# Perceiver block on one Trainium2 core: a scaling in halves, a product split in two, and a stage's first work done in the stage before it

## The chip, the cores and the metric

The kernel runs on one core of a Trainium2 chip. A core has TensorE (PE, matrix products and transposes into PSUM), VectorE (DVE), ScalarE (ACT), GpSimd (POOL) and SyncE (SP, which here only issues DMAs), each with its own queue of instructions; they meet through semaphores. The metric is the device time of one execution in microseconds.

## The reference

128 sequences of 32 tokens of width 256, each with a context of 257 rows, go through three residual steps. Everything is computed in float32.

```python
x = x + xattn(layernorm(x), ctx, ctx, W_Q, W_K, W_V, W_O)       # 16 heads of 64, softmax over 257 context rows
x = x + attn(layernorm(x), Wq, bq, Wk, bk, Wv, bv, Wf, bf)      # 16 heads of 16 over 32 tokens, ALiBi, half forward, half backward
x = x + ffn(layernorm(x), w_router, w_gate, w_up, w_down)       # 32 experts, one for each token, at most 160 tokens an expert

# xattn
q, k, v = Q @ W_Q, K @ W_K, V @ W_V                             # a head each
attn = softmax((q @ k.T) / sqrt(64));  return concat(attn @ v) @ W_O
# ffn
top1 = argmax(softmax(x @ w_router));  pos = place of the token among those of its expert
y = (silu(x @ w_gate) * (x @ w_up)) @ w_down                    # for pos < 160, else nothing
return x + y * gate
```

## The kernel before, in words

Four stages follow each other, and all engines meet between them (each is a block of its own; nothing of the next one starts before the last instruction of every engine in this one): a short preparation, cross attention (`cross_attention`), self attention with the routing (`self_attention`), and the experts (`experts`).

Cross attention takes the 128 sequences in 16 groups of 8 (`G`, `GB`). The groups 0 to 14 are a loop on each engine, the last one is written out behind it. Keys and values are never made: the queries are multiplied by the key weights (`qu`), scored against the context itself (`scores`), and the mixed context (`attend`, into `u`) is multiplied by the value weights (`head_values`). To keep precision, an operand of a product is split into a high and a low part, and three products are added (`PASSES`); ACT takes the high part, DVE the low one.

A batch is one sequence: 16 heads by 32 tokens, 512 rows of scores in four tiles `r` (`RT`). DVE takes the maximum of a tile (`maxs`), ACT the exponential with its sum (`exps`), and that empties one of the two PSUM banks of scores. After the fourth, DVE inverts the sums (`invert`), POOL multiplies the probabilities by them (`scale`, L371; in the last batch of a group DVE does it), PE turns them (`turn_p`, L689) in two halves `c` of the context, and `attend` follows. PE's order in `batches` is: two score tiles of batch b, turning of batch b - 1, the other two score tiles, `attend` of batch b - 1. POOL also subtracts the context's last row and splits the context (L356, L364, L366) for the batches ahead.

`between` stands between two groups: turning and `attend` of the last batch, the next group's queries, the heads' values of this group (eight pairs through two PSUM banks, copied by ACT and DVE), the output product of its first 128 tokens (`out_project(g, 0)`), the four score tiles of the next group's first batch, and the output product of its other 128 tokens. An output product is 24 matmuls, three passes of eight. DVE adds the residue (`add_out`) and SP stores the group's tokens to `x1` in memory (`store_x1`). At the end of the stage SP waits until the last store has landed.

Self attention begins with `keep_busy` on PE (four matmuls that compute nothing), the load of the first 256 tokens by SP, their statistics on DVE (`stats_1`), scale and shift on POOL (`rstd_1`), normalizing on ACT (`norm_1`), turning on PE (`turn_1`), a copy on ACT (`copy_xt`), and then keys, queries and values (L1318, L1337). SP loads the weights, ACT issues the loads of ten small tables, POOL clears `v_bd`. It then runs through the 16 groups as a pipeline written out in steps `r`.

## Time and profile before

| | us |
|---|---|
| median of three timed runs | 1719.17 |
| lowest and highest of them | 1713.98 and 1721.94 |
| profiled execution | 1715.02 |
| its span, first to last instruction | 1713.2 |
| PE busy (matmuls) | 1663.0, 97% |
| DVE, ACT, POOL busy | 1106.1, 997.5, 881.3 |

The busy time of PE is that of matmuls whose ends are modelled; they overlap, so it says where PE has work and not how well it works. The mean clock granted to PE is 0.992 of full. The profile's stages: preparation up to 20 us, cross attention up to 1324, the handover to self attention up to 1335, self attention up to 1578, experts to the end. In a timeline row stand the start in the span, the time from there to the end of the last instruction of the row, engine, line, operation, the tile written and those read, form, count, and in brackets how long the engine had stood still and what released it.

### The profile page before, as it was taken

What the parts mean: (1) busy time and instruction counts of PE and PEld (TensorE: products, weight loads), DVE (VectorE), ACT (ScalarE), POOL (GpSimd) and SP (SyncE); (2) the same over time, 40 slices, a digit from 0 to 9 for tenths busy, and PEclk for the clock granted to TensorE, in tenths of its full rate; (3) what the DMA queues carried; (4) which work ended last, traced back from release to release, by engine and by line L of the source; (5) the groups of instructions that cost most, each with busy time, mean ns of one, the idle gap of its engine ahead of it and who ended that gap; (6) DMA issues with size and microseconds to landing.
All of it is one profiled execution on the core that took longest, in us unless ns stands there. A gap on an engine that the chain in (4) does not pass through costs nothing. (4 is left out here: it accounts for less than half of the span.)

```text
span 1713.2 us, 42792 instructions
## 1 busy us (share of the span) xinstructions
PE 1663.0 (97%) x13864; PEld 1439.1 (84%) x13864; DVE 1106.1 (65%) x2454; ACT 997.5 (58%) x2543; POOL 881.3 (51%) x914
## 2 busy tenths in 40 slices
PE   6999999999999999999999999999998899998997
PEld 5888888888889898988888888888886688885986
DVE  5666666666666766666766666666664588883222
ACT  5656566656566665656565656666663577772221
POOL 4827263545546372828272736455462466664333
PEclk9999999999999999999999999999999999999999
DMA  5413231322323141414141323233230566664682
GB/s 177 131 48 110 64 108 59 98 81 76 97 60 105 51 120 37 131 32 135 33 124 53 112 65 98 74 83 89 67 96 7 161 188 197 200 181 142 211 322 70
DMA packets 128535, 183.79 MB, mean 107 GB/s; under 512 B 29960, under 2 KB 77836, under 8 KB 128080
## 3 DMA queue, kind: packets, MB, share of 16 engines
q1 hardware_dynamic: 122000, 169.80, 34.1%
q0 software_dynamic: 4480, 12.14, 1.9%
q10 hardware_dynamic: 1984, 0.92, 0.2%
q8 instruction: 43, 0.70, 0.2%
q14 instruction: 28, 0.23, 0.0%
HBM read 147.31 MB, written 37.04 MB: 108 GB/s over the span
## 5 line engine op out<-in xcount | busy, mean ns | idle before, releaser
L371 POOL TENSOR_TENSOR prob<-prob,rinv 128x1024 f32<-128x1024 f32 x112 | 212.1, 1894 | 470.3 <-DVE rinv L554 470.3
L651 PE MATMUL s_bank<-ct,qu 128*128 128x258 f32 x3072 | 425.9, 288 | 9.9 <-ACT prob L459 7.8
L651 PEld LDWEIGHTS s_bank<-ct,qu 128*128 128x128 f32 x3072 | 391.0, 189 | 37.5 <-ACT prob L459 25.2
L651 PE MATMUL u_bank<-pt,cs 128*128 128x512 f32 x1536 | 378.6, 395 | 0.2 <-ACT pt L427 0.2
L459 ACT ACTIVATE prob<-s_bank,negmax 128x257 f32<-128x257 f32 x512 | 241.3, 474 | 223.4 <-DVE negmax L550 211.0
L651 PEld LDWEIGHTS u_bank<-pt,cs 128*128 128x128 f32 x1536 | 280.0, 188 | 58.4 <-ACT pt L427 0.5
L550 DVE TENSOR_REDUCE negmax<-s_bank 128x1 f32<-128x257 f32 x512 | 205.6, 419 | 99.0 <-PE s_bank L651 99.0
L546 DVE TENSOR_SCALAR u<-u_bank,c_last_group 128x512 f32<-128x512 f32 x128 | 96.1, 751 | 187.9 <-ACT u L448 187.9
L356 POOL TENSOR_TENSOR craw<-craw,clast 128x512 f32<-128x512 f32 x128 | 175.5, 1377 | 8.5 <-POOLq L68 8.1
L448 ACT ACTIVATE u<-u_bank,c_last_group 128x512 f32<-128x512 f32 x128 | 88.2, 689 | 155.7 <-PE u_bank L651 155.7
L366 POOL TENSOR_TENSOR cs<-craw,cs 128x512 fp32r<-128x512 f32 x128 | 172.6, 1349 | 10.3
L526 DVE TENSOR_TENSOR pt<-pt_bank,pt 128x512 fp32r<-128x512 f32 x256 | 172.8, 680 | 0.1
L427 ACT ACTIVATE pt<-pt_bank 128x512 fp32r<-128x512 f32 x256 | 138.5, 599 | 1.0 <-PE pt_bank L689 1.0
L689 PE MATMUL pt_bank<-identity,prob 128*128 128x128 f32 x1024 | 133.8, 274 | 1.0 <-POOL prob L371 1.0
L723 PE MATMUL pt_bank<-u,w_v 128*64 128x256 f32 x1024 | 124.6, 385 | 1.4 <-DVE u L546 1.2
L530 DVE TENSOR_TENSOR ct<-ct_raw,ct 128x516 fp32r<-128x516 f32 x128 | 112.7, 881 | 19.8 <-ACT ct L438 19.8
L364 POOL CAST cs<-craw 128x512 fp32r<-128x512 f32 x128 | 101.8, 795 | 46.1 <-PE u_bank L651 46.1
L689 PEld LDWEIGHTS pt_bank<-identity,prob 128*128 128x128 f32 x1024 | 113.8, 141 | 8.2 <-issue 7.7
L651 PE MATMUL m_bank<-x_norm_t,w_q 128*128 128x256 f32 x768 | 107.2, 290 | 5.5 <-ACTq L423 5.5
L651 PEld LDWEIGHTS m_bank<-x_norm_t,w_q 128*128 128x128 f32 x768 | 97.5, 192 | 11.9 <-ACTq L423 6.3
L526 DVE TENSOR_TENSOR qu<-s_bank,qu 128x512 fp32r<-128x512 f32 x128 | 82.5, 686 | 37.5 <-ACT qu L427 37.5
L723 PEld LDWEIGHTS pt_bank<-u,w_v 128*64 128x64 f32 x1024 | 68.0, 136 | 39.3 <-issue 2.5
(168 smaller groups left out, 2568.2 us busy)
## 6 DMA issues: line engine op xcount, KB each, us to landing
ct_raw<-in_ctx_t SPq DMA_DIRECT2D x128, 258.0 KB, 2.7
craw<-in_ctx SPq DMA_DIRECT2D x128, 256.0 KB, 3.5
w_expert<-in_w_ffn SPq DMA_DIRECT2D x32, 768.0 KB, 5.9
clast<-in_ctx SPq DMA_DIRECT2D x128, 128.0 KB, 3.7
buf_d<-empty_rows SPq DMA_DIRECT2D x16, 642.5 KB, 6.2
rows<-buf_d SPq DMA_DIRECT2D x32, 257.0 KB, 3.7
v_d<-v_sb SPq DMA_DIRECT2D x16, 272.0 KB, 3.5
v_bd<-v_d SPq DMA_DIRECT2D x64, 68.0 KB, 2.3
```

What stands on the lines that cost most here:

```text
L356: pool.tensor_tensor(craw[:, b % CS, :, :], craw[:, b % CS, :, :], clast[:, b % 2, :].unsqueeze(1).broadcast_to([P, KC, D]), ALU.subtract) ...
L364: pool.tensor_copy(cs[:, s, 0, :, :], craw[:, b % CS, :, :]).then_inc(c_hi, 1)
L366: pool.tensor_tensor(cs[:, s, 1, :, :], craw[:, b % CS, :, :], fp(cs[:, s, 0, :, :]), ALU.subtract).then_inc(c_split, 1)
L371: pool.tensor_tensor(prob[:, b % 2, :, 0:LM], prob[:, b % 2, :, 0:LM], rinv[:, b % 2, :].unsqueeze(2).broadcast_to([P, RT, LM]), ALU.mult) ...
L427: nc.scalar.activation(out, held(what, out), ACT.Copy).then_inc(done, 1)
L459: nc.scalar.activation(prob[:, b % 2, r, :], bank_of(("s", b, r))[:, 0:LK], ACT.Exp, bias=negmax[:, b % 2, r:r + 1], accum_out=rowsum[:, b ...
L526: dve.tensor_tensor(out, held(what, out), fp(hi), ALU.subtract).then_inc(empties_of(what), 1)
L530: dve.tensor_tensor(ct[:, b % 2, 1, :, :], traw[:, b % CT, :, :], fp(ct[:, b % 2, 0, :, :]), ALU.subtract).then_inc(ct_lo, 1)
L550: dve.tensor_reduce(negmax[:, b % 2, r:r + 1], bank_of(("s", b, r))[:, 0:LK], AX.X, ALU.max, negate=True).then_inc(s_max, 1)
L651: mm = pe.matmul(out, w, m, start=first and i == 0, stop=last and i == len(terms) - 1)
L689: mm = pe.transpose(out[:, r * P:(r + 1) * P], prob[:, b % 2, r, c * P:(c + 1) * P], ident[:, :])
L723: mm = pe.matmul(bank_of(("e", p))[s * DK:(s + 1) * DK, 0:GT], wv[:, c * H * DK + h * DK:c * H * DK + (h + 1) * DK], u[:, c, :, h, :], sta ...
```

## The change

Four things are edited.

- POOL's scaling is two instructions, one for each half `c` of the context, each with its own count of `p_scaled`; turning waits for its half. DVE's scaling in the last batch counts twice.
- The output product of a group's second 128 tokens is issued in two parts: the first pass (8 matmuls) between the second and the third score tile of the next group's first batch, the other two (16) behind the fourth.
- The first tokens of self attention are loaded, normalized and turned within cross attention's last group. The tiles that they need lie where cross attention's tiles of the context (`craw`, `ct_raw`, `clast`) and of the normalized input (`x_norm_t`) are, so each load waits until these have been read for the last time. The ten small tables are loaded by SP ahead of the last group, the four weights within it. Self attention leaves all that out, and begins with the keys.
- The four `keep_busy` matmuls at the start of self attention go, and five stand at the end of cross attention.

The tiles of the other stages move by a constant in SBUF; their sizes stay.

```diff
@@ cross_attention, sync @@
             group(0, first=True)
             with sp.Fori(1, G - 1) as g:
                 group(g)
+            for to, name in (("bq", "s_bq"), ("bk", "s_bk"), ("bv", "s_bv"), ("mask", "head_mask"), ("alibi", "alibi"), ("upto", "upto"), ("rank", "rank")):
+                sp.dma_start(own[to][:, :], ins[name]).then_inc(own["small_in"], 16)
...
             group(G - 1, last=True)
+
+            sp.wait_ge(ct_lo, G * GB)
+            for i in range(2):
+                sp.dma_start(own["x1"][:, i], x1_rows[i]).then_inc(own["x_in"][i], 16)
+
+            sp.wait_ge(c_split, G * GB)
+            for n, name in ((1, "wk"), (0, "wq"), (2, "wv")):
+                sp.dma_start(own["w_self"][:, n], ins[f"s_{name}"].rearrange("(c p) n -> p c n", p=P)).then_inc(own[f"{name}_in"], 16)
...
             store_x1(G - 1)
@@ cross_attention, gpsimd @@
-                pool.tensor_tensor(prob[:, b % 2, :, 0:LM], prob[:, b % 2, :, 0:LM], rinv[:, b % 2, :].unsqueeze(2).broadcast_to([P, RT, LM]),
-                                   ALU.mult).then_inc(p_scaled, 1)
+                for c in range(KC):
+                    half = prob[:, b % 2, :, c * P:(c + 1) * P]
+                    pool.tensor_tensor(half, half, rinv[:, b % 2, :].unsqueeze(2).broadcast_to([P, RT, P]), ALU.mult).then_inc(p_scaled, 1)
...
+            mv1 = own["mv"]
+            pool.wait_ge(own["aggr_ok"], 1)
...
+            pool.tensor_tensor(own["shift"][:, :, :], mv1[:, :, 0:1], own["rstd"][:, :, :], ALU.mult).then_inc(own["shift_ok"], 1)
@@ cross_attention, scalar, between @@
                 for j in range(0, NP, 2):
+                    if n is None and j == 4:
+                        act.wait_ge(own["shift_ok"], 1)
+                        for c in range(KC):
+                            op = nc.scalar.activation(own["xn"][:, c, :], own["x1"][:, 0, c, :], ACT.Identity,
+                                                      scale=own["rstd"][:, c, :], bias=own["shift"][:, c, :])
+                        op.then_inc(own["xn_ok"], 1)
...
+                if n is None:
+                    act.wait_ge(own["xt_full"], 1)
+                    nc.scalar.activation(own["xt"][:, 0].rearrange("p c t -> p (c t)"), s_bank[0][:, :], ACT.Copy).then_inc(own["xt_ok"], 1)
@@ cross_attention, vector, between @@
                 if g is not None:
                     u_take(g, GB - 1)
+                if n is None:
+                    dve.wait_ge(own["x_in"][0], 16)
...
+                        op = dve.bn_aggr(own["mv"][:, c, :], own["stats"][:, c, :])
+                    op.then_inc(own["aggr_ok"], 1)
@@ cross_attention, tensor @@
-                pe.wait_ge(p_scaled, g * GB + b + 1)
+                pe.wait_ge(p_scaled, (g * GB + b) * KC + c + 1)
...
                     if n is None:
 
+                        pe.wait_ge(own["xn_ok"], 1)
+                        for c in range(KC):
+                            for t in range(KC):
+                                mm = pe.transpose(s_bank[0][:, c * GT + t * P:c * GT + (t + 1) * P], own["xn"][:, t, c * P:(c + 1) * P], ident[:, :])
+                        mm.then_inc(own["xt_full"], 1)
...
-                    for r in range(RT):
-                        scores(n, 0, r)
+                    scores(n, 0, 0)
+                    scores(n, 0, 1)
                 if g is not None:
-                    out_project(g, 1)
+                    out_project(g, 1, last=False)
+                if n is not None:
+                    scores(n, 0, 2)
+                    scores(n, 0, 3)
+                if g is not None:
+                    out_project(g, 1, first=False)
...
             between(G - 1, None)
+            keep_busy(pe, s_bank[1], ident, 5)
@@ self_attention @@
-            load_x1(0)
-            sp.dma_start(w_self[:, 1], ins["s_wk"].rearrange("(c p) n -> p c n", p=P)).then_inc(wk_in, 16)
...
-                if 0 <= r + 2 < G:
+                if 1 <= r + 2 < G:
                     rstd_1(r + 2)
...
-            keep_busy(pe, o_b[1], ident, 4)
```

The border of two groups on PE, before: `m_bank` holds output products (`w_o`, `heads`), `s_bank` scores (`ct`, `qu`).

```order
L651 MATMUL m_bank<-w_o,heads 128x256 x24
L675 ISA
L679 REGISTER_ALU
L651 MATMUL s_bank<-ct,qu 128x258 x6
L679 REGISTER_ALU
L651 MATMUL s_bank<-ct,qu 128x258 x6
L679 REGISTER_ALU
L651 MATMUL s_bank<-ct,qu 128x258 x6
L679 REGISTER_ALU
L651 MATMUL s_bank<-ct,qu 128x258 x6
L651 MATMUL m_bank<-w_o,heads 128x256 x24
```

And the same place after it:

```order
L692 MATMUL m_bank<-w_o,heads 128x256 x24
L716 ISA
L720 REGISTER_ALU
L692 MATMUL s_bank<-ct,qu 128x258 x6
L720 REGISTER_ALU
L692 MATMUL s_bank<-ct,qu 128x258 x6
L692 MATMUL m_bank<-w_o,heads 128x256 x8
L720 REGISTER_ALU
L692 MATMUL s_bank<-ct,qu 128x258 x6
L720 REGISTER_ALU
L692 MATMUL s_bank<-ct,qu 128x258 x6
L692 MATMUL m_bank<-w_o,heads 128x256 x16
```

Eight matmuls of the second output product have moved between the two pairs of score tiles; nothing else has.

The end of cross attention and the start of self attention on PE, before (the branches are the ends of the blocks; `xn1` is the normalized tile, and the products into `bank0`, `bank3` and then `bank1` are keys and queries):

```order
L651 MATMUL m_bank0<-w_o,heads 128x256 x24
L651 MATMUL m_bank1<-w_o,heads 128x256 x24
L169 UNCONDITIONAL_BRANCH
L1301 UNCONDITIONAL_BRANCH
L62 MATMUL bank7<-identity 128x512 x4
L1306 MATMUL bank0<-identity,xn1 128x128 x4
L1318 MATMUL bank0<-xt,w_self 128x256 x2
```

And after it:

```order
L822 MATMUL s_bank0<-identity,xn1 128x128 x4
L692 MATMUL m_bank0<-w_o,heads 128x256 x24
L692 MATMUL m_bank1<-w_o,heads 128x256 x24
L62 MATMUL s_bank1<-identity 128x512 x5
L169 UNCONDITIONAL_BRANCH
L1323 UNCONDITIONAL_BRANCH
L1340 MATMUL bank0<-xt,w_self 128x256 x2
```

The four transposes have moved from behind the branches to ahead of the two output products, and keep-busy from behind the branches to ahead of them, with five matmuls for four.

## Rows read from the trace of the kernel before

**Rows 1.** Stretches: us, then busy us (count) by engine, clock, DMA share, GB/s.

```profile
20.30:1323.70 1303.40, 1288.10 (x9769) 1122.96 (x9768) 870.85 (x1851) 804.81 (x2108) 679.50 (x576) 1.00 0.29 81
1323.70:1335.00 11.30, 6.07 (x13) 2.44 (x13) 2.39 (x6) 1.81 (x4) 3.99 (x10) 0.85 0.70 213
```

**Rows 2.** Timeline of PE at the last border; columns as told above.

```profile
1249.35 1.62 PE L651 MATMUL s_bank<-ct,qu 128*128 128x258 f32 x12
1251.36 1.71 PE L651 MATMUL s_bank<-ct,qu 128*128 128x258 f32 x12 [0.39 <-ACT prob L459]
1252.90 3.00 PE L651 MATMUL m_bank<-w_o,heads 128*128 128x256 f32 x24
1255.74 1.59 PE L651 MATMUL s_bank<-ct,qu 128*128 128x258 f32 x12
1257.17 1.03 PE L689 MATMUL pt_bank<-identity,prob 128*128 128x128 f32 x8
...
1263.75 1.03 PE L689 MATMUL pt_bank<-identity,prob 128*128 128x128 f32 x8
1264.67 1.71 PE L651 MATMUL s_bank<-ct,qu 128*128 128x258 f32 x12
```

**Rows 3.** Timeline of DVE and POOL beside it.

```profile
1252.59 0.70 DVE L530 TENSOR_TENSOR ct<-ct_raw,ct 128x516 fp32r<-128x516 f32 x1 [1.16 <-ACT ct L438]
1253.20 0.75 DVE L550 TENSOR_REDUCE negmax<-s_bank 128x1 f32<-128x257 f32 x2
1254.97 1.89 POOL L371 TENSOR_TENSOR prob<-prob,rinv 128x1024 f32<-128x1024 f32 x1 [25.53 <-DVE rinv L554]
...
1261.68 1.91 POOL L371 TENSOR_TENSOR prob<-prob,rinv 128x1024 f32<-128x1024 f32 x1
```

**Rows 4.** POOL's groups by form: count | busy us, mean ns | idle before.

```profile
L371 POOL TENSOR_TENSOR prob<-prob,rinv 128x1024 f32<-128x1024 f32 x112 | 212.1, 1894 | 470.3 <-DVE rinv L554 470.3
L356 POOL TENSOR_TENSOR craw<-craw,clast 128x512 f32<-128x512 f32 x128 | 175.5, 1377 | 8.5 <-POOLq L68 8.1 <-DMA craw<-in_ctx 0.3
...
L1004 POOL TENSOR_TENSOR prob_self<-prob_self,rowmax 128x512 f32<-128x512 f32 x32 | 33.5, 1048 | 50.9 <-DVE rowmax L1199 50.9
```

**Rows 5.** Timelines of DVE, ACT and PE in the last group's heads.

```profile
1308.01 0.75 DVE L546 TENSOR_SCALAR u<-u_bank,c_last_group 128x512 f32<-128x512 f32 x1 [2.20 <-ACT u L448]
1310.37 0.42 DVE L526 TENSOR_TENSOR heads<-pt_bank,heads 128x256 fp32r<-128x256 f32 x1 [1.60 <-ACT heads L427]
...
1314.00 0.38 ACT L427 ACTIVATE heads<-pt_bank 128x256 fp32r<-128x256 f32 x1 [0.78 <-PE pt_bank L723]
...
1317.84 5.91 PE L651 MATMUL m_bank<-w_o,heads 128*128 128x256 f32 x48 [0.99 <-DVE heads L526]
```

**Rows 6.** Timeline of the handover.

```profile
1326.87 0.38 SPq L926 DMA_DIRECT2D x_tile<-x_d  x1
1326.92 5.37 PE L62 MATMUL bank<-identity 128*128 128x512 f32 x8 [3.17 <-PEq L169]
1329.80 0.75 DVE L1176 BATCH_NORM_STATS2 stats<-x_tile 128x6 f32<-128x256 f32 x2 [5.59 <-DMA x_tile<-x_d]
1332.44 1.09 ACT L1056 ACTIVATE xn<-x_tile,shift,rstd 128x256 f32<-128x256 f32 x2 [15.17 <-POOL shift L983]
...
1335.02 3.69 PE L1318 MATMUL bank<-xt,w_self 128*128 128x256 f32 x16 [0.78 <-ACT xt L1063]
```

**Rows 7.** Timeline of PE's weight loads at the end of self attention.

```profile
1576.33 0.19 PEld L62 LDWEIGHTS bank<-identity 128*128 128x128 f32 x1 [0.24 <-issue]
1576.76 0.19 PEld L62 LDWEIGHTS bank<-identity 128*128 128x128 f32 x1 [0.24 <-issue]
1578.04 0.30 PEld L62 LDWEIGHTS ebank<-identity 128*128 128x128 f32 x2 [1.09 <-issue]
```

**Rows 8.** Timelines of SP and POOL ahead of the last group.

```profile
1198.68 0.34 SPq L313 DMA_DIRECT2D clast<-in_ctx  x1
...
1209.04 1.30 POOL L356 TENSOR_TENSOR craw<-craw,clast 128x512 f32<-128x512 f32 x1
```

More of the change, by code:

```diff
@@ L163, in _, with cross_attention @@
             keep_busy(pe, unread, ident, 2)
-def cross_attention(nc, ins, wq, wq_raw, wkt, wkt_raw, wv, wo, wo_raw, cxt, xnt, craw, clast, traw, half, eps, minus, ident, empty, c_in, l_in, t_in, late_in, scratch):
+def cross_attention(nc, ins, wq, wq_raw, wkt, wkt_raw, wv, wo, wo_raw, cxt, xnt, craw, clast, traw, half, eps, minus, ident, empty, c_in, l_in, t_in, late_in, scratch, own):
     with ExitStack() as ctx:
@@ L610, in between @@
                     u_take(g, GB - 1)
+                if n is None:
+                    dve.wait_ge(own["x_in"][0], 16)
+                    for c in range(KC):
+                        dve.bn_stats(own["stats"][:, c, :], own["x1"][:, 0, c, :])
+                    dve.drain()
+                    for c in range(KC):
+                        op = dve.bn_aggr(own["mv"][:, c, :], own["stats"][:, c, :])
+                    op.then_inc(own["aggr_ok"], 1)
                 if n is not None:
@@ L725, in head_values, with out_project @@
                 mm.then_inc(fills["pt"], 1)
-            def out_project(g, t):
-                pe.wait_ge(*emptied(g, ("e", NP - 2)))
-                pe.wait_ge(*emptied(g, ("e", NP - 1)))
-                pe.wait_ge(*bank_free(g, ("out", t)))
-                product(bank_of(("out", t))[:, 0:D],
-                        [(heads[:, i, p, t * P:(t + 1) * P], wo[:, j, p * D:(p + 1) * D])
-                         for i, j in PASSES for p in range(NP)]).then_inc(fills["m"], 1)
+            def out_project(g, t, first=True, last=True):
+                if first:
+                    pe.wait_ge(*emptied(g, ("e", NP - 2)))
+                    pe.wait_ge(*emptied(g, ("e", NP - 1)))
+                    pe.wait_ge(*bank_free(g, ("out", t)))
+                mm = product(bank_of(("out", t))[:, 0:D],
+                             [(heads[:, i, p, t * P:(t + 1) * P], wo[:, j, p * D:(p + 1) * D])
+                              for i, j in PASSES[0 if first else 1:len(PASSES) if last else 1] for p in range(NP)], first, last)
+                if last:
+                    mm.then_inc(fills["m"], 1)
             def batches(g):
@@ L802, with self_attention @@
 SKIP = float(4 * EXPERTS * CAP)
-def self_attention(nc, ins, scratch, w_expert, we_in, ident, out):
+def self_attention(nc, ins, scratch, w_expert, we_in, ident, out, w_self, w_f, x1, xn, xt, w_r, bq, bk, bv, mask, bf, alibi, upto, rank, token,
+                   stats, mv, rstd, shift, wk_in, wq_in, wv_in, wf_in, small_in, late_in, x_in, aggr_ok, var_ok, rstd_ok, shift_ok, xn_ok, xt_full, xt_ok):
     with ExitStack() as ctx:
@@ L886, in self_attention @@
         OW = HS * HV
-        wk_in, wq_in, wv_in, wf_in, small_in, late_in = (sem(f"{n}_loaded") for n in ("s_wk", "s_wq", "s_wv", "s_wf", "small", "late"))
         set_pool, v_ones, bf_full, bf_ok = (sem(n) for n in ("set_pool", "v_ones", "bf_full", "bf_ok"))
         q_scaled, bv_ok, bk_ok = sem("q_scaled"), sem("bv_wide_ok"), sem("bk_mask_ok")
-        x_in = [sem(f"x1_in{s}") for s in range(2)]
         xb_in = [sem(f"xb_in{s}") for s in range(2)]
@@ L1688, in _, with first_of_self, sb, sem @@
                     gate_up(e + 2)
-def cross_weights(nc, ctx):
+def first_of_self(nc, ctx):
+    def sb(name, shape, dt=F32):
+        return ctx.enter_context(nc.sbuf_tensor(name, shape, dt))
+    def sem(name):
+        return ctx.enter_context(nc.semaphore(name))
+    def alias(name, shape, dt=F32):
+        with nc.sbuf_tensor(name, shape, dt) as t:
+            pass
+        return t
+    place = dict(craw=alias("craw", [P, CS, KC, D]))
+    own = dict(w_self=sb("w_self", [P, 3, KC, D]), w_f=sb("w_f", [P, KC, D]))
+    place["traw"] = alias("ct_raw", [P, CT, KC, LT])
+    own["x1"] = sb("x1_tile", [P, 2, KC, D])
+    sb("behind_x1", [P, CT * KC * (LT - D)])
+    place["clast"] = alias("clast", [P, 2, D])
+    own["xn"] = sb("xn1", [P, KC, D])
+    place["xnt"] = alias("x_norm_t", [P, 2, KC, GT], F32R)
+    own["xt"] = sb("xt", [P, 2, KC, GT])
+    own.update(w_r=sb("w_r", [P, KC, EXPERTS]), bq=sb("bq_col", [P, KC]), bk=sb("bk_col", [P, KC]), bv=sb("bv_col", [P, KC]),
+               mask=sb("head_mask_tile", [P, HR]), bf=sb("bf_rows", [P, D]), alibi=sb("alibi_tile", [P, HS * SQ]),
+               upto=sb("upto", [P, P]), rank=sb("rank", [P, EXPERTS]), token=sb("token", [P, T // P]),
+               stats=sb("stats1", [P, KC, 6]), mv=sb("mean_var1", [P, KC, 2]), rstd=sb("rstd1", [P, KC, 1]), shift=sb("shift1", [P, KC, 1]))
+    own.update((f"{n}_in", sem(f"{n}_loaded")) for n in ("wk", "wq", "wv", "wf", "small", "late"))
+    own["x_in"] = [sem(f"x1_in{s}") for s in range(2)]
+    own.update((f"{n}_ok", sem(f"ln1_{n}")) for n in ("aggr", "var", "rstd", "shift", "xn"))
+    own.update(xt_full=sem("xt_full"), xt_ok=sem("xt_ok"))
+    return own, place
+def cross_weights(nc, ctx, craw, traw, clast, xnt):
     def sb(name, shape, dt=F32R):
```

66 lines of the change are left out of this document (22 added, 44 removed).

## Prediction

> **What bounds the kernel now.** I read four views in this order: busy time by stretch, the timeline of PE at a border between two groups of cross attention, the timeline of the other engines beside it, and the timeline of the handover to self attention.
>
> By stretch, cross attention is 1303 of the 1713 us of the span, and PE is busy for 1288.1 of its 1303.4 us at the full clock [rows 1]. So in that stage only the few places where PE stands still can give time, and each of them is small. The stretch of 11.3 us behind it is another matter: PE is busy 6.07 us there, at a mean clock of 0.85, and that work is keep-busy matmuls that compute nothing.
>
> At a border PE has output product 0, the four score products of the next group's first batch, output product 1, and then the next batch [rows 2]. Twelve score matmuls take 1.43 us where nothing holds them (1255.74 to 1257.17). The 24 of the border take 3.55 (1249.35 to 1252.90) instead of 2.86, as the second pair waits for the exponential to empty its bank. That is 0.69 us; the pattern stands at all 15 borders. Elsewhere in a batch turning the probabilities does not wait much for scaling: PE begins 0.31 us after the scaling's end at the border's first batch (1254.97 + 1.89 = 1256.86, turned at 1257.17) and 0.16 after it at the second (1261.68 + 1.91 = 1263.59, turned at 1263.75) [rows 2, 3]. I take 0.16 as the least that lies between the two, because POOL is late there: it comes to that scaling straight from other work.
>
> At the handover the end of cross attention's last product (1317.84 + 5.91 = 1323.75) [rows 5] is followed by the store of the last rows, the meeting of all engines, after which everything begins at 1326.87, the load of the first rows, their statistics at 1329.80, normalizing at 1332.44, turning, and keys at 1335.02 [rows 6]. That is 11.27 us from the last product to the first useful matmul.
>
> **The handover.** The change takes load, statistics, normalizing and turning of the first 256 tokens out of this chain. What remains late is the meeting of the engines. The store and its landing need 1326.87 - 1323.75 = 3.12 us. But the new five keep-busy matmuls stand on PE ahead of the meeting. Each is two records, and at full clock a record takes 0.43 us (1576.33 to 1576.76) [rows 7]; ten take 4.30, longer than the store. So PE comes last. What a meeting costs behind PE is shown at the end of self attention, where PE also has keep-busy ahead of it: the last weight load is at 1576.76, the next block's first at 1578.04, 1.28 later instead of 0.43, and the load runs one record ahead, so 0.42 us are added. Keys can then begin 4.30 + 0.42 = 4.72 us behind the last product, and 11.27 - 4.72 = 6.55 are saved. If the meeting costs nothing more than PE's own queue it is 6.97; if it costs a whole record more, 6.1.
>
> The clock does not add to this. Before, PE's eight records took 5.37 us [rows 6] instead of 3.44, as part of them ran at the 1.2 GHz level (mean clock 0.85 there [rows 1]) after PE had stood still for 3.17 us. But keys were waiting for the first rows, not for these. After, keep-busy follows the product without a gap, so keys should meet 2.4 GHz as they did before.
>
> What is inserted into the last group has a price. On DVE the statistics stand behind the last u (1308.01 + 0.75) and take 0.75 us [rows 6] and a short aggregation, up to 1309.5 and a little; the first head's subtraction comes at 1310.37 [rows 5]: hidden. POOL's four small operations have an idle engine. From statistics to normalizing it is 1332.44 - 1329.80 = 2.64 us [rows 6], so the scale and shift are there by 1311.4. ACT reaches the normalizing after the fourth head, 0.78 us ahead of the fifth [rows 5], at 1313.22, and needs 1.09 us [rows 6]; the fifth head's copy, at 1314.00, starts at 1314.3 instead. As heads pass through two banks, that 0.3 us reaches the output product. The transposes lie in PE's wait of 0.99 us ahead of that product [rows 5]; they cost nothing, and without that cover less than 1.0, the four of them. Net: 6.55 - 0.3 = **6.3 us**, bounds 5.4 to 6.9.
>
> SyncE issues ten small loads ahead of the last group's context loads. An issue takes 0.34 to 0.38 us [rows 6, 8], so ten take about 4. The load of the last rows for the last group's first batch, issued at 1198.68, moves to about 1202.5; it is used at 1209.04 [rows 8]. The load of the first rows was used 2.93 us after its issue [rows 6]; with as much here some 3.5 us are left, which the ten loads, being in the same queue, may use up in part. Without this cover POOL would be late once, by what the load lacks. The loads of weights and first rows wait until their places are free, behind the last context load, when the queue has nothing else, and are needed 15 us later. Self attention itself begins with everything at hand; its later loads, experts included, are released by its own steps and move with it.
>
> **The border.** Eight of the 24 matmuls of output product 1 now stand between the score pairs. 24 take 2.84 us, so eight take 0.95: the second pair starts at 1249.35 + 1.43 + 0.95 = 1251.73, behind 1251.36, when its bank was free [rows 2]. PE comes to turning at 1251.73 + 1.43 + 1.89 + 1.43 = 1256.48 instead of 1257.17.
>
> The scaling does not come earlier. The two last maxima start at 1253.20, when DVE has done the context's low part (1252.59 + 0.70) [rows 3], not when PE is done; so scaling still starts at 1254.97. Unhalved it would end at 1256.86 and let PE turn at 1257.02: of 0.69 only 0.15 would be left. How long a half takes no row shows. The nearest is self attention's subtraction on POOL, also 512 elements a partition against an operand repeated along the row: 1048 ns, which fits the whole scaling (1894 for 1024) with 0.2 us fixed [rows 4]. The other end is a POOL operation of that size on two full operands, 1377 [rows 4]. I take 1.05, as operand and size are alike.
>
> Two halves then take 2.06 (POOL rows overlap by 0.04), and the second ends at 1257.03, turned at 1257.19. PE is ready for it at 1256.48 + 0.40 = 1256.88 and waits 0.31: 0.38 of the gain is left. At the next batch POOL is late anyway. Its scaling began 4.82 us behind the end of the one before, so now at 1261.85, and the second half is ready at 1261.85 + 2.06 + 0.16 = 1264.07. Before, PE left this turning at 1264.67 [rows 2], so with four transposes to go it may come at 1264.27 without loss. The gain left is **0.2 us a border**, times 15 = **3.0 us**. In later batches POOL has had idle time ahead of each scaling (470.3 us over 112) [rows 4], and 0.2 more per scaling fits. With h for a half the border gives 4 x (1.10 - h): 0.69 us at most (nothing left late), a loss of 1.1 at h = 1.377.
>
> The Trainium skill has a rule that speaks against halving (GPSIMD Engine Reference, section 3.1): an operation with two inputs runs at about 2.6 cycles an element, since both reads share one port. At its 1.2 GHz, by an estimate from that page, a half takes 1.11 us or more, the border loses 0.04 us, and the whole change gives 5.7 us. The row of the whole scaling, 1894 ns for 1024 elements, is below the 2219 that the rule would make of it, so I stay with the row.
>
> **Sum.** 6.3 + 3.0 = 9.3 us. The profiled execution took 1715.02 us; that gives 1705.7. Its span is 4.2 us below the median of the three timed runs, 1719.17, which themselves lie 8 apart; on the median the forecast is **1710**.
>
> **Rivals.**
> Nothing late behind the border: PE keeps the whole 0.69, 10.4 us in all, and with the handover 16.7: 1702.5. For it speaks that POOL's order could settle otherwise once PE is earlier; against it that the second scaling starts straight from other POOL work in every group. 0.13.
>
> The border gives nothing, or something in the last group is later than I think (heads, the loads moved ahead): the handover alone, 1713, and 1716 if the handover gives 3. For it speaks that the gain of 0.2 is the difference of terms of some us each. 0.26.
>
> Slower: halves cost as POOL operations with two full operands do, 1.377 us. Then POOL's chain through the first two scalings decides at each border: 1.1 x 15 = 16.5 lost, 6.3 won, 1729. It takes over from h = 1.205, where the border loses 0.42 and eats the handover. Against it speaks the 1048 ns row. 0.08.
>
> The change doesn't do what it says: keys still wait behind the meeting, for weights scaled on ACT or for a table that has come late. queries, not keys, wait for ACT's scaling, and the tables are issued 120 us ahead; a wait here would cost under 1 us and is within the forecast's own range (1711).
>
> **Numbers.** Forecast 0.53 (1706 to 1714), the others as given. 0.5% is 8.6 us, about what a measurement of this kernel can tell from no change, so the bound lies at 1710.6, in the middle of the forecast. What no term covers is how the stages behind fall when they begin earlier; the three runs' spread of 8 us says what such things can be worth. Faster: 0.28 of the forecast, 0.13, 0.04 of the second rival: 0.45. Same: 0.25 and 0.21: 0.46. Slower: 0.09. The range is 1702 to 1717.
>
> **What would show it.** Keys about 4.7 us behind the last output product, with PE the last to come to the meeting and no stretch at 1.2 GHz there; scaling rows of 1.05 us, 224 of them; no wait ahead of the second score pair at a border, and a wait of about 0.3 us for POOL ahead of the second half of turning in the first two batches of a group; borders that cost 0.2 us less. It is wrong if halves take over 1.2 us, if PE's wait at the border only moves, if the first head copies move by more than 0.3 us, or if self attention waits for a load.

## The result, and the profile after

The changed kernel takes 1710.95 us (median of 10 runs, 1706.16 to 1714.93); the kernel before, run between them, 1717.42 (10 runs). The ratio is 0.996, with a 95% interval from 0.9944 to 0.9976: 6.9 us faster (4.1 to 9.6), where 9.3 were forecast. The profiled execution after took 1713.56 us with a span of 1711.5, which is in the upper half of its own runs; before it was 1715.02 and 1713.2. So its totals understate the gain, but its stages show where it came from and where it went.

Busy time by stretch of the changed kernel: length, then busy time of PE, PE's weight loads, DVE, ACT and POOL, PE's granted clock, DMA share and GB/s. The first two answer to [rows 1], the third is self attention's first step.

```profile
20.30:1319.90 1299.60, 1290.81 (x9773) 1124.47 (x9774) 900.34 (x1855) 807.60 (x2111) 693.93 (x692) 1.00 0.30 83
1319.90:1324.67 4.77, 4.33 (x11) 1.61 (x10) 0.42 (x1) 0.16 (x1) 0.17 (x3) 1.00 0.16 55
1324.67:1338.65 13.98, 9.84 (x96) 7.43 (x97) 6.38 (x12) 5.39 (x12) 5.82 (x8) 0.88 0.19 59
```

Cross attention is 3.8 us shorter, and the stretch between it and the first keys is 4.8 us instead of 11.3, at full clock. Then comes a row that nothing in the profile before answers to: the first step takes 13.98 us at a mean clock of 0.88. Before, it took 10.13.

PE's timeline at the last border after the change, which answers to [rows 2]:

```profile
1245.76 1.60 PE L692 MATMUL s_bank<-ct,qu 128*128 128x258 f32 x12
1247.20 1.11 PE L692 MATMUL m_bank<-w_o,heads 128*128 128x256 f32 x8
1248.15 1.61 PE L692 MATMUL s_bank<-ct,qu 128*128 128x258 f32 x12
1249.59 2.08 PE L692 MATMUL m_bank<-w_o,heads 128*128 128x256 f32 x16
1251.51 1.62 PE L692 MATMUL s_bank<-ct,qu 128*128 128x258 f32 x12
1252.97 1.16 PE L730 MATMUL pt_bank<-identity,prob 128*128 128x128 f32 x8
1253.89 1.68 PE L692 MATMUL s_bank<-ct,qu 128*128 128x258 f32 x12
...
1259.63 1.38 PE L730 MATMUL pt_bank<-identity,prob 128*128 128x128 f32 x8
1260.77 1.45 PE L692 MATMUL s_bank<-ct,qu 128*128 128x258 f32 x10
```

Twelve score matmuls, eight of the output product, twelve score matmuls, with no wait between them. From the first score matmul to the first one behind the second turning it is 1260.77 - 1245.76 = 15.01 us; before it was 1264.67 - 1249.35 = 15.32 [rows 2].

POOL's scaling, as a group by form (count | busy us, mean ns | idle before), and at this border:

```profile
L387 POOL TENSOR_TENSOR prob<-prob,rinv 128x512 f32<-128x512 f32 x224 | 229.8, 1047 | 456.4 <-DVE rinv L587 456.4
```

```profile
1251.37 2.05 POOL L387 TENSOR_TENSOR prob<-prob,rinv 128x512 f32<-128x512 f32 x2 [25.62 <-DVE rinv L587]
...
1258.25 2.05 POOL L387 TENSOR_TENSOR prob<-prob,rinv 128x512 f32<-128x512 f32 x2
```

224 halves of 1047 ns, the value that was taken from subtraction's 1048 [rows 4]. The second halves end at 1253.42 and 1260.30, in the middle of PE's two turnings: those turnings are held, as the rows of 1.16 and 1.38 show beside 1.03 before [rows 2].

The last group and the handover after the change, DVE, ACT, PE and SP, which answer to [rows 5, 6]:

```profile
1304.04 0.75 DVE L579 TENSOR_SCALAR u<-u_bank,c_last_group 128x512 f32<-128x512 f32 x1 [2.20 <-ACT u L472]
1304.70 0.74 DVE L647 BATCH_NORM_STATS2 stats<-x_tile 128x6 f32<-128x256 f32 x2
1309.15 1.08 ACT L522 ACTIVATE xn<-x_tile,shift,rstd 128x256 f32<-128x256 f32 x2
1310.13 0.37 ACT L451 ACTIVATE heads<-pt_bank 128x256 fp32r<-128x256 f32 x1
1313.95 5.99 PE L692 MATMUL m_bank<-w_o,heads 128*128 128x256 f32 x48 [0.40 <-DVE heads L559]
1319.77 4.45 PE L62 MATMUL s_bank<-identity 128*128 128x512 f32 x10
1320.49 0.39 SPq L306 DMA_DIRECT2D x_d<-xg  x1
1324.67 3.69 PE L1340 MATMUL bank<-xt,w_self 128*128 128x256 f32 x16 [0.45 <-PEq L169]
```

Statistics follow the last u, normalizing stands between the heads; PE runs ten keep-busy records without a gap behind the last product, and keys follow 0.45 us behind them, 4.90 us after the first of the ten (1319.77 to 1324.67). Counted as the prediction counts, from the end of the last product's row (1313.95 + 5.99 = 1319.94), it is 4.73 us.

The first step, DVE, POOL, ACT and PE:

```profile
1325.67 3.00 DVE L1298 TENSOR_SCALAR bk_mask<-head_mask_tile,bk_col 128x4 f32<-128x4 f32 x1
1324.91 3.73 POOL L1061 MEMSET v_bd<- 128x4352 f32 x1
1329.03 1.93 ACT L1100 ACTIVATE k_bd<-bank,bk_mask,head_mask_tile 128x256 f32<-128x256 f32 x4 [3.80 <-DVE bk_mask L1298]
1330.84 0.85 ACT L1109 ACTIVATE q_t<-bank,bq_col 128x256 f32<-128x256 f32 x2
1331.84 3.54 PE L1359 MATMUL bank<-w_self,xt 128*128 128x256 f32 x8 [3.47 <-ACT q_t L1109]
```

A product of 4 elements a partition takes 3.00 us on DVE. It ends at 1328.67, as POOL's memset of `v_bd` does (1324.91 + 3.73 = 1328.64). ACT waits 3.80 us for it, PE 3.47 for ACT; and the values, 1.97 us in the first experiment below, take 3.54, as PE meets them at the 1.2 GHz level (mean clock 0.54 from 1331.84 to 1335.31).

By stages, from the two traces, in us (each from the start of the first record of one kind to that of the next; the last two are parted by the end of PE's last record):

| stage | before | after | difference |
|---|---|---|---|
| start to the first output product | 110.99 | 111.05 | +0.1 |
| to the last record of the last output product | 1212.47 | 1208.61 | -3.9 |
| to the first keys | 11.55 | 5.02 | -6.5 |
| first step (keys to keys) | 10.13 | 13.98 | +3.9 |
| 14 steps (second keys to the last) | 189.30 | 189.08 | -0.2 |
| last keys to the experts' first PE record | 43.62 | 45.30 | +1.7 |
| to the first down product | 11.97 | 10.64 | -1.3 |
| to PE's last record | 113.72 | 118.66 | +4.9 |
| to the end | 9.45 | 9.18 | -0.3 |

The border and the handover together are worth 10.4 us; 3.9 of it are lost in the first step, and the rows from there to the end lose 5.0 more. The experiments ask what each of these is.

### The profile page after: what moved, and what is told of

It is laid out like the page before. It is cut to its first block and busy times, and to the rows that moved or that the text cites. A ratio compares the mean times of both kernels' runs of the same rounds, so it can differ in the third digit from the quotient of the medians.

```text
span 1711.5 us, 42907 instructions
## 1 busy us (share of the span) xinstructions
PE 1666.4 (97%) x13866; PEld 1442.5 (84%) x13866; DVE 1135.1 (66%) x2454; ACT 998.9 (58%) x2543; POOL 895.1 (52%) x1026
## 5 line engine op out<-in xcount | busy, mean ns | idle before, releaser
L387 POOL TENSOR_TENSOR prob<-prob,rinv 128x512 f32<-128x512 f32 x224 | 229.8, 1047 | 456.4 <-DVE rinv L587 456.4
L563 DVE TENSOR_TENSOR ct<-ct_raw,ct 128x516 fp32r<-128x516 f32 x128 | 143.0, 1117 | 19.8 <-ACT ct L462 19.8
L730 PE MATMUL pt_bank<-identity,prob 128*128 128x128 f32 x1024 | 140.0, 275 | 1.0 <-POOL prob L387 0.5
L692 PE MATMUL m_bank<-w_o,heads 128*128 128x256 f32 x768 | 100.9, 284 | 0.4 <-DVE heads L559 0.4
```

What stands on the lines that cost most here:

```text
L387: pool.tensor_tensor(half, half, rinv[:, b % 2, :].unsqueeze(2).broadcast_to([P, RT, P]), ALU.mult).then_inc(p_scaled, 1)
L563: dve.tensor_tensor(ct[:, b % 2, 1, :, :], traw[:, b % CT, :, :], fp(ct[:, b % 2, 0, :, :]), ALU.subtract).then_inc(ct_lo, 1)
L692: mm = pe.matmul(out, w, m, start=first and i == 0, stop=last and i == len(terms) - 1)
L730: mm = pe.transpose(out[:, r * P:(r + 1) * P], prob[:, b % 2, r, c * P:(c + 1) * P], ident[:, :])
```

## The experiments

My theory of the first step: GpSimd's memset and VectorE's mask product (`bk_mask`) exclude each other; before the change, the product came late in the memset and so lost little. The rival: something that it reads is late. My theory of the last stages: they have waits of their own that differ from run to run and have nothing to do with the change. Ratios are to the kernel before, run in turn with the kernel named.

### The mask product ahead of the memset

```diff
                 if r == -1:
-                    dve.memset(v_sb[:, :, :, :, :], 1.0).then_inc(v_ones, 1)
                     dve.wait_ge(small_in, 16 * 8)
                     dve.tensor_scalar(bk_mask[:, :, 0], mask[:, :], bk[:, 1:2], None, ALU.mult).then_inc(bk_ok, 1)
+                    dve.memset(v_sb[:, :, :, :, :], 1.0).then_inc(v_ones, 1)
```

> The changed kernel with one line of self attention's first step moved: VectorE's mask product (bk_mask) ahead of its memset of v_sb, so that it runs before GpSimd's memset of v_bd begins. In the changed kernel the mask product took 3.00 us (0.51 before the change), ended with GpSimd's memset, and keys to values took 7.17 us (4.89 before). My theory, that the two engines exclude each other while the mask product runs: it now takes 0.5 us again, values follow keys by 4.9 us, no 1.2 GHz stretch falls in the first step, the first step takes about 10.1 us instead of 13.98, and the whole run is some 3.85 us shorter than the changed kernel: about 1707 us, ratio to the kernel before 0.994. Rival: the mask product is late because what it reads comes late (table or weights), or values wait for ScalarE's other work: then the step stays near 14 us and the time near 1711.

Measured: 1702.65 us, 0.9918 (0.9903 to 0.9933). The first step of this run on DVE, POOL and PE:

```profile
1323.51 0.23 DVE L1297 TENSOR_SCALAR bk_mask<-head_mask_tile,bk_col 128x4 f32<-128x4 f32 x1 [4.13 <-PEq L169]
1323.90 3.73 POOL L1061 MEMSET v_bd<- 128x4352 f32 x1
1328.83 1.97 PE L1359 MATMUL bank<-w_self,xt 128*128 128x256 f32 x8 [1.48 <-ACT q_t L1109]
```

```profile
1323.66:1334.08 10.42, 8.27 (x97) 6.35 (x97) 5.51 (x12) 5.39 (x12) 5.82 (x8) 1.00 0.25 79
```

The same instruction on the same data takes 0.23 us once it is ahead of the memset, and the first step 10.42 us at full clock. The rival falls: the product began at once, so nothing that it reads was late. Before the change the memset ran from 1332.55 to 1336.28, and the mask product, itself late by a table, from 1335.79 to 1336.30: it was held there too, but only at the memset's end. Over all fourteen traces of this case the product began 0.24 us or more before the memset's end in seven; there it took from 0.26 to 3.00 us and always ended within 0.03 us of the memset. In the other seven it began ahead of the memset, behind it, or 0.10 us before its end, and took 0.23. Not every VectorE operation is held: in this run VectorE's own memset (0.96 us), the first product into `k_bd` (1.28) and the statistics behind it (0.74) ran beside the same memset in the time that they take elsewhere.

The expected 1707 was 4 us too high; 3.6 us of the gain are seen in this step, the rest lies within what two intervals leave.

### The border alone, and its two halves apart

Two edits of the change on the kernel before. The split product:

```diff
-                    for r in range(RT):
-                        scores(n, 0, r)
+                    scores(n, 0, 0)
+                    scores(n, 0, 1)
+                if g is not None:
+                    out_project(g, 1, last=False)
+                if n is not None:
+                    scores(n, 0, 2)
+                    scores(n, 0, 3)
...
-                    out_project(g, 1)
+                    out_project(g, 1, first=False)
```

and the scaling in halves:

```diff
-                pool.tensor_tensor(prob[:, b % 2, :, 0:LM], prob[:, b % 2, :, 0:LM], rinv[:, b % 2, :].unsqueeze(2).broadcast_to([P, RT, LM]),
-                                   ALU.mult).then_inc(p_scaled, 1)
+                for c in range(KC):
+                    half = prob[:, b % 2, :, c * P:(c + 1) * P]
+                    pool.tensor_tensor(half, half, rinv[:, b % 2, :].unsqueeze(2).broadcast_to([P, RT, P]), ALU.mult).then_inc(p_scaled, 1)
...
-                pe.wait_ge(p_scaled, g * GB + b + 1)
+                pe.wait_ge(p_scaled, (g * GB + b) * KC + c + 1)
```

Both:

> The kernel before with scaling in halves and the split output product, without the earlier start of self attention. The trace of the changed kernel shows the period of a group 0.24 us shorter; 15 borders and what lies in the last group make 3.6 to 3.9 us: ratio 0.998. The rest of the program should show the rows of the kernel before: keys some 11.3 us behind the last output product. Rival, that the border's gain is given back where cross attention ends or in the experts: ratio 1.000.

The split alone:

> The kernel before with only the split output product; the scaling stays whole. The prediction's sum: of the 0.69 us that the second score pair waited, 0.15 us a border are left, since the first turning then waits for the whole scaling; 15 borders give 2.3 us, ratio 0.9987. If split alone already gives the whole of the border's 0.24 us, the halves are idle: 3.6 us, ratio 0.998. If it gives nothing, ratio 1.000.

The halves alone:

> The kernel before with only the scaling in halves; the output product stays whole. Halves of 1.05 us make 2.06 to 2.09 instead of 1.89; at the border PE comes 0.40 us later to the second half than to the first. By the formula of the prediction the first turning could begin 0.8 us earlier where it waits for GpSimd (0.31 us at the border): gain there up to 0.2 to 0.3 us a border, 3 to 4 us in all, if the next batch's scaling is not what sets it; if it is (GpSimd comes straight from other work), nothing or 0.1 lost: ratio 1.000 to 1.001. I hold the second: ratio 1.000.

| kernel | ratio (95%) | us | period of a group | PE past 1st turning | PE past 2nd turning |
|---|---|---|---|---|---|
| before | 1 | | 81.09 | 11.57 | 18.34 |
| split alone | 0.9989 (0.9978 to 0.9999) | -1.9 | 80.97 | 11.44 | 18.21 |
| halves alone | 1.0004 (0.9992 to 1.0016) | +0.7 | 81.11 | 11.58 | 18.35 |
| both | 0.9961 (0.9948 to 0.9974) | -6.7 | 80.75 | 11.15 | 17.96 |

The last three columns are medians over the groups in each trace, in us. The last two are the start of the score matmul behind a turning, counted from the first output product of the border. Split alone gives 0.12 a group, where 0.15 was worked out, and its trace shows the wait that stands in the way:

```profile
1253.64 1.59 PE L651 MATMUL s_bank<-ct,qu 128*128 128x258 f32 x12
1255.48 1.09 PE L689 MATMUL pt_bank<-identity,prob 128*128 128x128 f32 x8 [0.25 <-POOL prob L371]
```

Halves alone give nothing, and both together 0.34: the halves gain only where the split has brought PE to the turning sooner. The 0.34 are more than the 0.2 forecast: 15 x 0.34 = 5.1 us. That the time fell by 6.7 (4.5 to 8.9) fits with them; the 3.6 to 3.9 that I expected, from the changed kernel's period of 80.83, were too low. Why the period is 80.83 there and 80.75 here stays open.

### The handover alone

The change without the two edits above (their diffs the other way round).

> The changed kernel with the whole scaling and the whole output product of the kernel before: the earlier start of self attention alone. The prediction's term was 6.3 us. The trace shows 6.4 gained up to keys and 3.85 lost again in self attention's first step, so 2.5 us are left at the second step's keys; ratio 0.9985. If the lost part comes from the border's edits after all, the first step takes 10.1 us here and 6.4 us are left: ratio 0.996.

Measured: 1.0007 (0.999 to 1.0025), so no gain, where 2.5 us were expected. Its trace has 5.02 us from the last record of the last product to keys and a first step of 13.78, as expected; but the period of a group is 81.27 instead of 81.09, and to the last product it loses 2.2 us that neither theory names.

### Keep-busy three and none

Both with the mask product moved as above.

```diff
-            keep_busy(pe, s_bank[1], ident, 5)
+            keep_busy(pe, s_bank[1], ident, 3)
```

> The changed kernel with the mask product moved ahead, and three keep-busy matmuls ahead of the meeting of the engines instead of five. PE's own queue then takes 6 x 0.43 = 2.58 us, less than the store and its landing (3.12 us by the trace of the kernel before), so if the meeting is set by the last to come, keys follow the last product by about 3.3 to 3.6 us instead of 4.90: 1.3 to 1.6 us less than the same kernel with five, about 1705.5. PE then stands idle for some 0.6 to 0.9 us before keys; if the clock stays at full speed the gain holds. Rival: the meeting or ScalarE's work behind it sets keys, and they stay at 4.9: no change.

And none at all:

> The changed kernel with the mask product moved ahead, and no keep-busy matmuls ahead of the meeting of the engines. PE stands idle for about 3.2 us from the last product to keys. Keys begin as with three, 3.3 to 3.6 us behind the last product. If the idle stretch brings the granted clock down to 1.2 GHz, as after the 3.17 us of idle time in the kernel before, then keys and what follows run at half speed for some 3.4 us (one such stretch in the lists of the clock), losing 1 to 1.7 us of PE work where PE is what is waited for: no better than five keep-busy matmuls. If the clock stays up: 1.5 us less than with five.

Measured: 0.9909 (0.9888 to 0.9931) with three, 0.9935 (0.9915 to 0.9956) with none. PE's timeline with three:

```profile
1317.66 2.74 PE L62 MATMUL s_bank<-identity 128*128 128x512 f32 x6
1321.14 3.69 PE L1340 MATMUL bank<-xt,w_self 128*128 128x256 f32 x16 [0.74 <-PEq L169]
```

and with none:

```profile
1322.33 6.58 PE L1339 MATMUL bank<-xt,w_self 128*128 128x256 f32 x16 [3.32 <-PEq L169]
```

```profile
1322.33:1328.91 6.58, 6.58 (x16) 4.94 (x16) 3.42 (x8) 2.49 (x6) 4.29 (x6) 0.55 0.26 81
```

In both, keys begin 3.3 us behind the end of the last product's row, 1.4 earlier than the 4.7 with five: PE was indeed the last to come to the meeting. With three or none the store is: SP waits 1.7 us for it to land and then 0.2 for the meeting, where it waited 1.6 with five. After 0.74 us of idle time keys take 3.69 us; after 3.32 us they meet a clock of 0.55 and take 6.58. What none gains at the meeting, 1.4 us, is less than the 2.4 that its first step loses (12.85 us instead of 10.42), and the 2.4 are more than the 1 to 1.7 expected. This is read from one trace of each; the times rank three ahead of none (4.7 us by their medians), but do not tell five (0.9918) from either.

### The experts' weight loads

In the changed kernel SP issues four weight loads of 768 KB in a row, and a load of rows behind them. SP's queue, and the chain of waits (start, us, what):

```profile
1600.25 1.90 SPq L1499 DMA_DIRECT2D w_expert<-in_w_ffn  x4
1603.12 0.75 SPq L1558 DMA_DIRECT2D rows<-buf_d  x1
```

```profile
1603.12 13.46 DMA rows<-buf_d
1616.59 0.04 issue
1616.63 0.51 PE ebank L1658 x2
```

The rows need 13.46 us to land, and PE waits for them. The edit issues one weight load behind each load of rows:

```diff
-                i = e // EG - 2 + NW // EG
-                if e % EG == 2 and NW // EG <= i < GROUPS:
-                    sp.wait_ge(y_full, rest_of(i - NW // EG) + 1)
-                    for k in range(EG):
-                        load_experts(nc.sync, ins, w, w_in, i * EG + k)
+                i, k = (e - 2) // EG - 2 + NW // EG, (e - 2) % EG
+                if e >= 2 and NW // EG <= i < GROUPS:
+                    if k == 0:
+                        sp.wait_ge(y_full, rest_of(i - NW // EG) + 1)
+                    load_experts(nc.sync, ins, w, w_in, i * EG + k)
```

On the changed kernel:

> The changed kernel with the experts' weight loads issued one behind each load of rows, instead of four in a row. In the changed kernel the load of rows stood behind four weight loads of 768 KB and PE waited 5.0 us for rows in all in the experts (1.5 before). If these waits are what took the experts' part of the gain (5.0 us at their first product, 1.4 at the end), they go, and the run is 3 to 5 us shorter than the changed kernel. If weights then come later than rows did, the wait only moves: same time, or some us slower. If the waits lay in spread from run to run, they don't show on the path: within 1 us.

On the kernel before:

> The kernel before with the experts' weight loads issued one behind each load of rows. In the changed kernel this order took all waits for rows out of the experts: the profile showed 7.3 us less from the first down product to the last product, and the whole run was 0.36% faster. In the profile of the kernel before the same stretch is 2.3 us longer than in that run, so if the waits depend on the stage's own loads alone, this kernel is 2 to 5 us faster than the one it is made from: ratio 0.997 to 0.999. If the waits came with the changed kernel's earlier start, it gains at most the 2.3 us.

Measured: 0.9924 (0.9903 to 0.9945) and 0.9983 (0.9972 to 0.9993). PE's waits for these rows in the experts (us in total, times, longest), in the changed kernel:

```profile
PE ebank L1658 <- DMA rows<-buf_d: 5.0, 2, 2.8
```

With the new order there is no such line behind the first down product, on either kernel. From the first down product to PE's last record it is then 111.4 to 111.5 us, with the change, without it and with either part of it. With the old order it is 113.7 to 118.9 in nine traces, and the kernel before, with 113.72, had the shortest of them in its profile. PE's waits for rows in this stretch are 1.5 to 5.3 us in these nine: 1.5, 2.9, 2.9 and 5.3 in the four without the earlier start of self attention, 2.4 to 5.0 in the five with it. So the waits are there without the change, in a size that differs from trace to trace, and nothing shows that the 4.9 us in the table's last stages are the change's. In time the new order is worth 6.2 us on the changed kernel (1.7 to 10.7), where 3 to 5 were expected, and 2.9 on the kernel before (1.2 to 4.8).

### The parts again, without those waits

The same load order under the border alone, and under the handover alone.

> The halves and the split product on the kernel before, and the weight loads one behind each load of rows. Against the kernel before with that load order alone it shows what the border is worth at the end: by the prediction 3.0 us; by the periods of a group in the traces (81.09 before, 80.75 with both edits) 15 x 0.34 = 5.1 us.

> The earlier start of self attention alone (whole scaling, whole output product), and the weight loads one behind each load of rows. Against the kernel before with that load order alone it shows what the handover is worth at the end: by the prediction 6.3 us; by the trace, 6.5 up to keys less 3.7 in the first step, 2.8 us. The run without the new load order gave 0.0 (-1.7 to 4.3 us slower); its period of a group was 0.17 us longer than before (15 x 0.17 = 2.6 us), so if that comes with the code and not with the chip, nothing is left here either.

Measured: 0.9949 (0.9934 to 0.9965) and 0.9975 (0.9964 to 0.9987), against 0.9983 for the load order alone. So the border is worth 0.9949 / 0.9983, 5.8 us (some 3 either way), and the handover, as the change has it, 1.4 us (from 4 gained to 1.4 lost), which can't be told from nothing. With the mask product moved it is another matter: the first experiment and the border alone differ by the handover with that one line moved, and ran side by side, 0.9918 / 0.9961: 7.3 us (4 to 11). By the traces it is 6.5 up to keys, less 0.3 in the first step: 6.2.

The first step of the handover alone, with the new load order, shows what the clock adds:

```profile
1337.84 1.96 PE L1349 MATMUL bank<-w_self,xt 128*128 128x256 f32 x8 [3.47 <-ACT q_t L1099]
```

```profile
1330.67:1343.08 12.41, 8.26 (x96) 6.35 (x97) 6.39 (x12) 5.40 (x12) 5.82 (x8) 1.00 0.20 67
```

The wait of 3.47 us is that of the changed kernel, but the clock stays up and the step takes 12.41 us instead of 13.98. So the wait alone costs 2.0 us against the 10.42 with the line moved (2.3 against the 10.13 before the change), and some 1.6 more in runs in which the clock falls behind it.

The 1.7 us that the last steps of self attention lost are the clock as well. PE does the same work there in the changed kernel, and in it with the new load order (which touches nothing that early):

```profile
1544.07:1554.79 10.72, 9.01 (x99) 8.00 (x99) 4.50 (x21) 2.98 (x9) 6.04 (x10) 0.68 0.50 176
```

```profile
1542.49:1550.45 7.96, 6.00 (x99) 5.39 (x99) 4.53 (x21) 2.87 (x9) 6.05 (x10) 1.00 0.66 228
```

Over all fourteen traces the stretch from the last keys to the experts takes 42.4 to 42.5 us in five and 43.6 to 47.3 in nine. The nine are seven of the eight kernels with the earlier start of self attention, and two of the six without it: the kernel before itself (43.62) and one border kernel (47.20). So the loss is not bound to the change, as one kernel with it has none and one without it lost 4.8. Whether the earlier start makes it more frequent is not settled: both traces of the handover alone lost 2.9.

What stays open is the 2.2 us that the handover alone loses in cross attention. Both pairs have it (81.27 against 81.09 a group, 81.30 against 81.15), with the border edits it is 0.1 to 1.4 us. It is spread over many products, of 0.01 to 0.03 us each, with no wait behind them; nothing that was run tells why.

### All three repairs

The changed kernel with the mask product moved, three keep-busy matmuls, and the weight loads one by one.

> The changed kernel with all three findings: the mask product ahead of VectorE's memset, three keep-busy matmuls instead of five, and the weight loads one behind each load of rows. The first two gave 0.9909 together, the third took 0.36% from the changed kernel (0.9960 to 0.9924). If they add, 0.987 to 0.988, about 1696 us. If the weight loads matter only in runs whose expert stage happens to wait, 0.989 to 0.990.

Measured: 1698.5 us, 0.9902 (0.9886 to 0.9917), 17 us faster than before. It has the lowest ratio of all, but the expected sum (0.987 to 0.988) was not reached: behind the first two (0.9909) the load order gave 1.2 us and not the 6 that it gave the changed kernel, with an interval of some 5 either way. That is the second of the two expected outcomes (0.989 to 0.990), but the interval leaves both open for this part.

## Why the prediction was right, and where it was not

The time came out 1 us from the forecast, and the gain 2.4 us below its sum. But the sum's two terms were both off, to opposite sides: the border gave 5.8 us where 3.0 were forecast, and the handover 1.4 where 6.3 were. That the errors nearly cancelled is luck. That the time came so close has a second reason: the kernel before has a median of 1717.42 over ten runs, 1.75 below the 1719.17 that the forecast started from.

**The handover, 6.3 us: reached up to keys, then lost.** The step that failed is "Self attention itself begins with everything at hand". The meeting went as worked out: PE last, 4.73 us from the end of the last product's row to keys against 4.72, no stretch at 1.2 GHz, and 6.5 us fewer up to keys against 6.55. I asked only whether data would be at hand for self attention, and said that the rest would move with it. What did not move with it is one memset on POOL: before, POOL had the scale and shift of the first rows ahead of it, which wait for their statistics, and it began 5.6 us behind the first small memsets (1326.91 to 1332.55); with these moved away it begins 0.4 us behind them (1324.48 to 1324.91), just ahead of DVE's mask product. That product now comes early too, 1.2 us behind the meeting (1325.67), as it no longer waits 3.77 us for a table. A wait for the mask product was not among the rivals; the one on weights and tables gave a wait there under 1 us, and it was 3.5. At the end the handover is worth 1.4 us, or 7.3 (4 to 11) with one line moved, which fits the 6.3.

The Trainium skill states a mechanism for this (SBUF — State Buffer, section "SBUF: two separate sides"): VectorE and GpSimd share one pair of ports to SBUF, and an operation of one engine, on VectorE's side one in a mode that uses both ports, holds it for its whole length while the other is blocked fully. The trace agrees: 3.00 us beside the memset, ending with it to 0.03 us, and 0.23 ahead of it. In which mode the mask product ran no trace shows.

**The price in the last group, 0.3 us: 0.1.** The normalizing took the place expected, and the fifth head's copy comes right behind it. But that copy is only 0.10 us later than before, counted from the last u (1310.13 - 1304.04 = 6.09 us, where it was 1314.00 - 1308.01 = 5.99 [rows 5]): the rows on ACT overlap by 0.1 us on both sides of the normalizing, which the sum left out (1309.15 + 1.08 = 1310.23). From the last u to the output product it is 1313.95 - 1304.04 = 9.91 us, where it was 1317.84 - 1308.01 = 9.83 [rows 5]. The transposes fit in PE's wait, of which 0.40 of 0.99 us is left.

**The border, 0.2 us each: 0.34.** The steps up to POOL held to a few hundredths: halves of 1.047 us for 1.05, the second score pair without a wait, the second half's end 7.66 us behind the first score matmul for 7.68 worked out, and at the second batch 14.54 for 14.56. What was mis-sized is what PE still has to do behind a late second half. I took 0.16 us to begin and 0.40 for four transposes, 0.56 in all; the medians in the trace with both edits give 0.46 (the second half ends at 17.50 on the scale of the table above, PE is past the turning at 17.96). The transposes take 0.41; PE begins them 0.06 us behind the half's end, so the 0.16, which was called the least, is the term that was wrong. And the one border that I read ended its second turning at 1264.67 [rows 2], 18.26 on that scale, while the median is 18.34. Together 0.18 at the second batch, of which 0.14 are left at the end of a group: 2.1 us in all, 5.1 instead of 3.0. That halves are needed (unhalved 0.15 of 0.69) was right: 0.12 without them.

The estimate from the Trainium skill's 2.6 cycles an element (GPSIMD Engine Reference, section 3.1), by which a half would take 1.11 us or more, did not hold for this operation: 1047 ns over 224 rows, with one operand repeated along the row.

**What no term covers.** The forecast named the stages behind as the unknown, with the spread of 8 us. Two things that vary there are seen now: the traces differ in how long the experts wait for rows behind weight loads, and in which of PE's pauses the clock falls. That these two make up that spread is not shown. With the load order changed, the six runs of the changed kernel lie 3.2 us apart instead of 8.8 for ten; but eleven of the kernel before with that order still lie 7.2 apart, and six of the kernel without keep-busy, in the old order, 2.5.

## What to carry to other kernels

When work is taken out of a chain, list what each engine then starts sooner, GpSimd's fills above all, and what runs beside it on VectorE: a small operation on the critical path belongs ahead of a long one on the other engine, and one moved line here gave 3.6 us by the traces, more than the 2.7 that the handover kept without it. Fill PE's pause only as far as the last to arrive needs it: by the traces five keep-busy matmuls made PE late, none cost the clock, three did neither. And keep large loads from lining up ahead of a small one that is waited for in the same queue.

## What the runs showed of the hardware

- A VectorE product held by GpSimd's memset shows as a long row on its own engine, not as a wait: 3.00 us instead of 0.23 for 4 elements a partition. The next row on DVE starts before it ends (1326.68 and 1328.67). A VectorE memset, a product into `k_bd` and statistics ran beside the same memset at their usual 0.96, 1.28 and 0.74 us.
- A PE pause of 3.32 us was followed by a clock of 0.55; one of 3.47 in the changed kernel by a fall and in the handover alone, with the new load order, by none (steps of 13.98 and 12.41 us); one of 0.74 by none.
- A load of 257 KB took 13.46 us to land behind four of 768 KB in the same queue; the median of such loads from 1590 to 1660 us is 4.6.
